# Normalisation, square and attention of a step in another order, with the last product evicted by ScalarE in the first half

### Which function is being tuned?

```python
# block 0: convolutions, gate, mixing product with group norm
x1 = (x - mean_c(x)) * rsqrt(var_c(x) + 1e-5) * ln_g + ln_b      # over the 64 channels of a pixel
x2 = silu(dw_conv(x1, w_dw3))
s  = dw_conv(x2, w_dw5) + dw_conv(x2, w_dw7, dilation=2) + dw_conv(x2, w_1x9) + dw_conv(x2, w_7x1)
s  = s * sigmoid(mean_hw(x2) @ w_gate.T)
m  = group_norm(einsum('oc,bchw->bohw', w_mix, s), 8 groups) * gn_g + gn_b
y  = x + 0.1 * (s + alpha * silu(m))
# block 1: attention over channels, 8 heads of 8 channels
q, k, v = standardised(qkv_w) @ y + qkv_b
a  = softmax(l2norm(q) @ l2norm(k).T * temperature)              # 8 x 8 per head
out = y + standardised(proj_w) @ (a @ v) + proj_b
```

### What was edited?

VectorE's list in a step: attention stages 0 to 6 come one slot later, the squares of slots 0 and 2 of the mixing product in slots 2 and 4 instead of 1 and 5, and each normalisation behind a later slot's sums or later work, so that slot 6 of one pair is normalised in the next step. TensorE's and ScalarE's lists are moved to suit. In the first half `keep_final` is done by ScalarE instead of VectorE: three slots ahead of the SiLUs, four between them.

```diff
-SQ_SLOT = {1: 0, 5: 2}
+SQ_SLOT = {2: 0, 4: 2}
...
# TensorE
                     for g in range(GROUPS):
                         if front:
                             transposes(g)
-
-                        if back and g in (0, 3, 4):
-                            attention({0: 0, 3: 4, 4: 5}[g])
-                        if g in (1, 3, 5):
-                            centre_next(g // 2)
+                        if back and g in (4, 5):
+                            attention(g)
+                        if g in (2, 4, 6):
+                            centre_next(g // 2 - 1)
                         if front and g:
                             mix(g - 1)
-                        if back and g == 1:
-                            attention(2)
+                        if back and g in (1, 2):
+                            attention({1: 0, 2: 2}[g])
...
# ScalarE
+                    def keep_final(f):
+                        if h + 1 == HALVES or not back:
+                            return
+                        if f == 0:
+                            act.wait_ge(ft_kept, (prev + 1) * 3)
+                        act.wait_ge(fin_ready, prev * GROUPS + f + 1)
+                        nc.scalar.activation(xb[(i - 1) % YBUF][:, f * PIX:(f + 1) * PIX],
+                                             ps[:, fin_banks[f % len(fin_banks)], 0:PIX],
+                                             ACT.Identity, bias=cv[:, 0:1]).then_inc(fin_kept, 1)
...
                     for g in range(GROUPS):
                         if front:
                             gated(g)
-                        if back and g == 4:
+                        if back and g == 5:
                             act.wait_ge(max_ready, prev + 1)
                             nc.scalar.activation(ex[:, :], lg[:, :], ACT.Tanh,
                                                  bias=sm[:, 0:1]).then_inc(tanh_ready, 1)
+                        if front and g:
+                            keep_mix(g - 1)
+                        if g in (2, 4, 6):
+                            square_next(g // 2 - 1)
                         if back and g == GROUPS - 1:
                             act.wait_ge(wpa_ready, prev + 1)
                             nc.scalar.activation(wpa[:, :], small[:, S_WPA:S_WPA + C], ACT.Copy).then_inc(wpa_kept, 1)
-                        if front and g:
-                            keep_mix(g - 1)
-                        if g in (1, 3, 5):
-                            square_next(g // 2)
                     if front:
                         keep_mix(GROUPS - 1)
+                    keep_final(0)
                     square_next(3)
+                    keep_final(1)
+                    keep_final(2)
...
                             square_next(g - 1)
                         if front:
                             silu3(g)
+                        if g < 4:
+                            keep_final(3 + g)
...
# VectorE
                     def normalise_next(slot):
-                        if h + 1 == HALVES or not back:
+                        mo = (i - 1) * GROUPS + slot
+                        if h + 1 == HALVES or mo < 0:
                             return
-                        mo = (i - 1) * GROUPS + slot
                         dve.wait_ge(rstd1_ready, mo + 1)
...
                     def keep_final(f):
+                        if h + 1 < HALVES:
+                            return
...
                     if back:
                         attention(0)
-                        attention(1)
                     for g in range(GROUPS):
-                        if back and 1 <= g <= 5:
-                            attention(g + 1)
+                        if back and g:
+                            attention(g)
                         if front:
                             skip(g)
                             if g in SQ_SLOT:
                                 mix_square(SQ_SLOT[g])
-                        if g in (2, 4, 6):
+                        if g in (3, 5):
+                            normalise_next(g // 2 - 2)
                             sums_next(g // 2 - 1)
-                        if g in (3, 5):
-                            normalise_next(g // 2 - 1)
                     if back:
                         attention(7)
                     if front:
                         mix_square(SQ_V[-1])
-                    normalise_next(2)
+                    normalise_next(1)
+                    sums_next(2)
...
                         if back:
                             keep_final(0)
-                        sums_next(3)
+                        normalise_next(2)
...
                     for g in range(GROUPS):
                         if back and not (front and g == 0):
                             keep_final(g)
                         if front and g >= 2:
                             skip_sum(g - 2)
-                        if g == 3:
-                            normalise_next(3)
-                    sums_next(4)
+                        if g == 1:
+                            sums_next(3)
                     if front:
                         skip_sum(GROUPS - 2)
-                    normalise_next(4)
+                    normalise_next(3)
+                    sums_next(4)
                     if front:
                         skip_sum(GROUPS - 1)
                     for slot in (5, 6):
+                        normalise_next(slot - 1)
                         sums_next(slot)
-                        normalise_next(slot)
+                    if not front:
+                        normalise_next(GROUPS - 1)
```

More of the change, by code:

```diff
@@ L1183, in normalise_next @@
                         v.scalar_tensor_tensor(
-                            out=z_out(i - 1, slot),
+                            out=z_out(mo // GROUPS, mo % GROUPS),
                             in0=ps[0:VALID, ONE_BANKS[mo % 2], :].rearrange("p (r b c) -> p r b c", r=GRP, b=2),
```

### What does the profiler show before the change?

One profiled execution on the slowest core, in us unless ns is written; L12 is line 12 of the kernel. 1 busy time (PEld: TensorE's weight loads), 2 busy tenths in 40 slices (PEclk: granted clock), 3 DMA queues, 4 the chain that ended last, 5 costly groups with the idle time before them and its releaser, 6 DMA issues.

```text
span 1389.5 us, 25001 instructions
## 1 busy us (share of the span) xinstructions
PE 1220.5 (88%) x8358; PEld 730.0 (53%) x8358; DVE 933.1 (67%) x1971; ACT 578.2 (42%) x1111; POOL 118.0 (8%) x103
## 2 busy tenths in 40 slices
PE   3665999999999788787887769999999997999996
PEld 3663444444444466565555634445444455556654
DVE  5889566666666376777776666666666644777775
ACT  2332332233333564555655313223333326766762
POOL 0000000000000023323323310000000000000000
PEclk9886999999999898999999789999999998999997
DMA  8855444444443313554343284444444420223312
GB/s 155 160 109 201 125 126 128 132 132 131 128 125 101 47 28 113 140 140 117 97 102 79 74 291 134 126 132 132 131 128 128 125 68 0 94 94 140 140 47 94
DMA packets 139414, 163.07 MB, mean 117 GB/s; under 512 B 65472, under 2 KB 131264, under 8 KB 135376
## 3 DMA queue, kind: packets, MB, share of 16 engines
q1 hardware_dynamic: 138272, 161.80, 42.0%
q10 hardware_dynamic: 1072, 0.35, 0.2%
HBM read 135.94 MB, written 26.18 MB: 117 GB/s over the span
## 4 chain that ended last, share of the span: by engine, by line
issue 42%; PE 36%; DVE 13%; ACT 4%; POOL 3%; DMA 1%; DVEq 0%; POOLq 0%; ACTq 0%
PE ps L573 18%; PE ps L628 3%; PE ps L558 3%; PE ps L719 3%; PE ps L551 3%; DVE zs L1079 2%; POOL rstd L491 2%; PE ps L654 2%; PE ps L769 2%; DVE sg L1049 2%; DVE var L1171 2%; PE ps L759 1%; DMA xs<-x 1%; DVE xball L1197 1%; DVE zs L1183 1%
## 5 line engine op out<-in xcount | busy, mean ns | idle before, releaser
L845 ACT ACTIVATE zs<-ps 127x448 f32 (+1 forms) x128 | 120.5, 942 | 432.0 <-PE ps L573 432.0
L573 PE MATMUL ps<-xs,tabs 128*128 128x432 f16 (+3 forms) x1344 | 252.8, 344 | 3.7 <-DVE xs L1130 3.7
L573 PE MATMUL ps<-xs,mb 128*128 128x432 f16 (+3 forms) x1344 | 249.7, 342 | 0.0
L1126 DVE CAST xs<-xs 128x448 f16<-128x448 f32 x128 | 50.4, 394 | 213.1 <-ACT xs L839 213.1
L573 PEld LDWEIGHTS ps<-xs,tabs 128*128 128x128 f16 x1344 | 127.0, 98 | 126.4 <-issue 19.8
L573 PEld LDWEIGHTS ps<-xs,mb 128*128 128x128 f16 x1344 | 126.4, 98 | 120.0 <-issue 21.4
L1110 DVE TENSOR_TENSOR xs<-zs,xs 128x448 f16<-128x448 f16 (+1 forms) x128 | 118.5, 926 | 21.0 <-DVE xs L1107 13.7
L654 PE MATMUL ps<-sg,mixT 128*128 128x448 f32 x224 | 112.0, 583 | 20.6 <-DVE ps L1204 17.1
L1127 DVE TENSOR_REDUCE xsum<-xs 128x448 f32 (+1 forms) x128 | 115.3, 900 | 0.0
L719 PE MATMUL ps<-xball,ftb 128*128 128x448 f32 x224 | 101.2, 578 | 14.6 <-DVE ftb L1268 9.5
L491 POOL TENSOR_TENSOR rstd<-var,k 128x8 f32<-128x8 f32 x56 | 94.2, 1682 | 155.4 <-DVE var L1174 155.4
(11 more groups left out here) (151 smaller groups left out, 1534.1 us busy)
## 6 DMA issues: line engine op xcount, KB each, us to landing
xball<-x SPq DMA_DIRECT2D x20, 1568.0 KB, 8.9
tabs<-tabm_dram SPq DMA_DIRECT2D x64, 448.0 KB, 3.6
mb<-tabm_dram SPq DMA_DIRECT2D x64, 448.0 KB, 3.8
y<-xball SPq DMA_DIRECT2D x15, 1568.0 KB, 5.3
tabs<-tab_dram SPq DMA_DIRECT2D x64, 168.0 KB
mb<-tab_dram SPq DMA_DIRECT2D x64, 168.0 KB
xs<-x SPq DMA_DIRECT2D x8, 896.0 KB, 6.4
xs<-x SPq DMA_DIRECT2D x4, 1568.0 KB, 11.8
```

The lines of the kernel that those rows point to most:

```text
L573: mm = nc.tensor.matmul(bank[:, cols(lo, hi)], tm[j][:, a, o:o + P], x2h[:, j % 2, b, cols(lo + d, hi + d)], start=(n_ == 0), stop=(n_ == ...
L845: nc.scalar.activation(channel(c)[0:VALID, :], ps[0:VALID, 2 + j % 2, 0:COLS], ACT.Copy).then_inc(conv_kept, 1)
```

### What were the times without the change?

| | |
|---|---|
| median of 3 runs | 1389.18 us (1388.19 to 1391.32) |
| the profiled execution, its span | 1391.32 us, 1389.5 us |
| TensorE products busy | 1220.5 us (88%) |
| VectorE busy | 933.1 us (67%) |
| ScalarE busy | 578.2 us (42%) |
| GpSimd busy | 118.0 us (8%) |
| granted TensorE clock, mean | 0.947 |

### What was expected?

It took the first half as a chain across engines with none full, and TensorE as busy 187 of 209 us in the second. First half 8 x 2 = 16 us less, second 3 more: 1389 - 16 + 3 = 1376 us, range 1362 to 1390.

### What happened to the run time?

The kernel now needs 0.95% more time.

The changed kernel takes 1402.69 us (median of 4 runs, 1401.44 to 1404.4) against 1389.88 us for the kernel before on the same chip: ratio 1.0095, 95% interval 1.0083 to 1.0108, so 12.8 us slower. The profiled execution's span is 1402.3 us.

What follows compares the result with a forecast made beforehand.

Steps and rivals of the forecast that it cites:

- The front: First-half steps, transposes, mixing product and attention algebra: 2 us shorter a step.
- three waits: First-half front: waits for GpSimd's power (5.4 us a step), the mixed slot's square (2.2) and attention's second stage (1.95) shrink.
- TensorE's 2.2 us for the square that held a bank: First-half front: TensorE's 2.2 us a step before reusing a bank shrinks, as the square comes one slot earlier.
- VectorE's wait for GpSimd's power: Placed in the first-half front, right behind the sums that feed GpSimd: 5.4 us a step, to be reduced.
- The 1.95 us ahead of the attention's second stage: First-half front: VectorE's 1.95 us wait shrinks, as that stage starts a slot later, behind other work.
- a longer wait for the attention's last product: End of the first-half front: attention ends nearer the front's end, so this wait grows by an estimated 1 us.
- The tail: First-half steps, behind the front: two terms cancel, so its length stays within half a microsecond.
- The four evictions between the SiLUs: First-half tail, on ScalarE: they delay its transposed evictions by 4 x 0.65 = 2.6 us.
- the last normalisation's departure: End of a first-half step: last power and normalisation, 2.5 us, leave the path to the next attention.
- a stretch where it had slack: First half: the seven evictions of 0.68 us were said to leave VectorE where it was not full.
- The second half: Only the attention's order changes; its later end may hold TensorE 0.3 us a step, 2 to 3 us in all.
- The forecast's rival: Tail costs 3 us a step, front gives back 2, second half loses 0.5: 1401 us; chance of slower 0.13.

### Why was the prediction wrong?

The forecast was 1376 us, range 1362 to 1390; the kernel takes 1402.7 us.

**The main cause.** The reordering puts two normalisations of the first half behind work that they don't need, and TensorE, which takes its products in order, stands before the centring product that wants their bank: 1.5 us twice in a step. TensorE waits 22.8 us for normalisations over the seven steps that have a front and back work, where the kernel before had 0.2. With only these two moved forward (behind slots 1 and 4 of the front instead of 3 and 5) the waits were 3.3 us, and the kernel took 1389.34 us instead of 1402.69: 13.35 us, as much as the change had lost. At the full clock the step fell from 41.89 to 39.55 us. Neither of the two was moved alone.

**The front, forecast 2 us shorter a step: this step failed.** At the full clock the time from the Gram matrix to the group statistics grew from 21.1 to 23.7 us. The argument took three waits off the front, and only one was there to take. TensorE's 2.2 us for the square that held a bank did go. VectorE's wait for GpSimd's power, put at 5.4 us a step, had only 0.64 us of it in the front, and that stayed (0.61); the other 5.0 lay in the tail, where they fell to 1.75. The 1.95 us ahead of the attention's second stage were read in a step that a fall of the clock had slowed; at the full clock the wait is 0.55 us before and after the change. On the other side the sum counted what VectorE waits for, and not who waits for VectorE: a normalisation moved later spares VectorE a wait and keeps the bank longer, which cost TensorE 3.0 us. The one cost that the forecast did name, a longer wait for the attention's last product, was put at 1 us and grew by 0.9 (0.74 to 1.61). Even with the two normalisations moved forward the front took 21.35 us, not less than before. There 0.3 us were won up to the folded matrix (16.3 to 16.0), the sums that now stand between it and the statistics took 0.8 (the reduction begins 2.57 us behind the matrix instead of 1.78), and 0.25 came back behind the reduction.

**The tail, forecast unchanged within half a microsecond: right in the number, by two terms that were both too large.** It went from 18.5 to 18.2 us at the full clock. The four evictions between the SiLUs were put at 2.6 us and the last normalisation's departure at 2.5. With the new order and the evictions back on VectorE the full-clock step is 0.83 us shorter (41.89 to 41.06), so the evictions on ScalarE cost 0.83, and the order alone had shortened the tail by 1.15 (18.5 to 17.35). In the kernel before, the same evictions cost 1.7 us in the tail and gave back 0.6 ahead of it. The forecast took VectorE's evictions off a stretch where it had slack; it had none there. In the 7.5 us behind the statistics it was busy for all 7.5 before, and for 4.4 after the change, when it waited for ScalarE's SiLUs, one by one. ScalarE went from 6.0 to 6.6 us busy. So the work moved from an engine that was full there to one that then worked without a break for the first 6.7 us, and ScalarE's SiLUs and transposed evictions release what follows: in the tail of one step TensorE's wait for the transposed evictions grew from 2.0 to 4.0 us.

**The second half, forecast 2 to 3 us slower: right in kind, too small.** The step went from 27.13 to 27.80 us, 0.67 where 0.3 was forecast, an estimate with no row behind it. TensorE stood 1.15 us in each for the softmax, 10.7 us in all against 2.7 before. With the attention at its old places in this half alone the kernel took 1394.89 us, 7.8 us less. A fall of the clock in one step (29.25 us, at a mean of 0.94) added 1.45.

**What the forecast left out: the clock.** It took all steps to be about 41 us at one price. A step of the kernel before takes 39.6 us at a granted clock of 1.00, 41.1 at 0.96 and 44.8 at 0.85, and such falls cost it 288.4 - 7 x 39.6 = 11 us in the seven steps. The changed kernel lost 5 of its 296.7 us there: at the full clock six of its steps take 41.9 us and the first, with one normalisation fewer to wait for, 40.1, 291.4 in all. So at the full clock the change costs 14 us in these steps (291.4 - 277.1); the clock hid 6 of them. What fell away ahead of the seven steps and what the second half added come on top: the seven steps begin 2.3 us earlier and end 6.0 us later than before, and the second half brings the difference to 12.

The forecast's rival, a slower kernel at 1401 us, was within 2 us of the result by luck. It had the tail 3 us longer a step and the front 2 shorter; the tail became 0.3 us shorter and the front 2.6 longer. The evictions that it named are a part: with them back on VectorE the kernel took 1390.31 us, 12.4 less than the changed one, some 5.8 of it work on the path and most of the rest fewer falls of the clock. The three parts (the two normalisations, the evictions, the attention of the second half) were 13.35, 12.4 and 7.8 us when taken out one by one, 33.5 together, and all three taken out at once gave 1369.62 us, 33.1 less.

What is left of the change then is 20 us faster than the kernel before. That is the size of the forecast gain, but not its mechanism, as the front is not shorter. The two profiled executions are 24.4 us apart: 6 of them are the seven shorter steps at the full clock (38.7 against 39.6, from the tail), 8.6 fewer falls of the clock in them, and 3 lie in the first step, which has only a front: from its first transposes to the first Gram copy it takes 27.2 us instead of 30.2, the earlier square being one of the differences. The rest lies outside these steps and was not traced to a part of the change. Why the clock fell less often in some orders than in others is open; no run set it apart.

### What carries over to other kernels?

Before an operation is moved later to spare its engine a wait, look up what it releases: a buffer given back later stops the in-order engine that wants it, and everything behind that. Before waits are added up, look up in which part of the step each lies and at which clock it was read: here 5.0 of 5.7 us lay in the other part, and a wait of 1.95 us was 0.55 at the full clock. Work moved off a busy engine gains nothing if it goes to the one whose operations release the next stage; compare the engines in the stretch itself, not by busy time over the step. Compare steps at the same granted clock first, and only then the sums: here a kernel lost 14 us of its own in seven steps and showed 8.

### What did the runs show of the hardware?

In these kernels TensorE's clock fell for a few microseconds at a time. In the kernel before, around the end of a step:

```profile
611.00:616.00 5.00, 3.75 (x60) 3.10 (x56) 1.88 (x4) 2.07 (x4) 2.71 (x2) 1.00 0.61 111
616.00:617.00 1.00, 0.00 (x0) 0.00 (x0) 0.94 (x4) 0.00 (x0) 0.00 (x0) 1.00 1.80 322
617.00:621.00 4.00, 3.89 (x16) 3.60 (x17) 1.92 (x6) 0.63 (x1) 0.00 (x0) 0.57 0.86 358
621.00:626.00 5.00, 5.00 (x38) 3.61 (x36) 4.05 (x13) 3.99 (x12) 2.01 (x2) 1.00 0.01 2
```

TensorE was busy 3.75 of 5 us and then idle for 1 (its whole idle stretch was 2.15 us); in the next 4 us, busy again, it had a mean clock of 0.57, that is mostly the lower of its two levels (1.2 of 2.4 GHz), and then the full one. This fall made the step 41.2 instead of 39.6 us. At the start of the step before, at 577.5 us, TensorE had waited as long for the same product, and the clock stayed at 1.00:

```profile
577.52 0.49 PE L660 MATMUL ps<-wqkT,gblk 128*128 128x128 f32 x2 [2.15 <-DVE ysum L1213]
```

The Trainium skill (TensorE: Matmul & The Clock Gate, "HAM oscillation — how this bites in real kernels") describes a kernel whose TensorE idles between bursts and begins each burst at the lower clock. The rows above agree in kind, but not each time: one of these two steps began at the lower clock and the other did not.

Which steps it hits is not fixed by the program alone: the kernel before with its evictions moved to ScalarE took from 1391.1 us at a mean clock of 0.952 to 1409.6 us at 0.941, while the changed kernel with evictions on VectorE stayed within 1388.7 to 1394.4 us at 0.957 to 0.961.
